# Two encoder layers on one core: later reciprocals, a later place for the maxima's transposes, and one output stage moved to the causal attention

### What does this kernel compute?

```python
x = x + attn0(layernorm(x), qkvw, qkvb, ow, ob)          # full softmax attention
x = x + layernorm(x) @ dequantize(q_scales, q_vals).T + bias
x = x + attn1(layernorm(x), wq, wk, wv, wo)              # rotary positions, causal softmax
x = x + ffn1(layernorm(x), k0, s0, k1, s1, k2, s2)       # three products with weights of +1 and -1

# both attentions
scores = einsum("bhqd,bhkd->bhqk", q, k) * scale         # (attn1: where(causal, scores, -1e30))
probs = softmax(scores, axis=-1)
out = einsum("bhqk,bkhd->bqhd", probs, v).reshape(B, T, C) @ wo
```

### What does the change do?

Four things. The reciprocal of a quad's sums is taken at slot 4v+10 instead of 4v+8 and stored at 4v+11 instead of 4v+9, for all quads but the 56th and the last three. The transposes of the maxima stood ahead of the slot's fillers and units; they now stand behind the fillers and behind the first k tile (three passes) of the slot's first unit, if that is no T. The third batch's first output stage (O, T and F of layer 0) begins at slot 125 instead of 113, where the causal part is, and the stages beside the causal attention take up to nine passes a slot (9.5 in the last) instead of 7 to 9; two layer-1 stages take K 2 and K 3 ahead of V 2. Fillers no longer take the extra bank before the causal part.

```diff
+LATE1 = [("T", 0), ("T", 1), ("T", 2), ("T", 3), ("Q", 0), ("Q", 1), ("V", 0), ("K", 0), ("K", 1),
+         ("V", 1), ("Q", 2), ("Q", 3), ("K", 2), ("K", 3), ("V", 2), ("V", 3)]
...
-    (POST0, 0, 2, 1, 113, 0), (PRE1, 1, 2, 0, 125, 8),
-    (POST0, 0, 3, 1, 138, 7), (PRE1, 1, 3, 0, 138, 8.5),
-    (POST1, 1, 0, 1, 170, 8), (POST1, 1, 1, 1, 202, 8), (POST1, 1, 2, 1, 234, 9),
+    (POST0, 0, 2, 1, 125, 9), (LATE1, 1, 2, 0, 125, 9),
+    (POST0, 0, 3, 1, 138, 9), (LATE1, 1, 3, 0, 138, 9),
+    (POST1, 1, 0, 1, 170, 9), (POST1, 1, 1, 1, 202, 9), (POST1, 1, 2, 1, 234, 9.5),
...
-        u = next(u for u in starts if u.slot >= s)
+        u = next(u for u in starts if u.slot >= s and (u.bank != MORE_BANK or s > CAUSAL))
...
-SUMS_AT = {4 * v + (5 if v == QUADS - 1 else 7): v for v in range(QUADS)}
-RECS_AT = {4 * v + (6 if v == QUADS - 1 else 8): v for v in range(QUADS)}
-RECS_OUT_AT = {4 * v + (7 if v == QUADS - 1 else 9): v for v in range(QUADS)}
+def sums_slots(v):
+
+
+    if v == QUADS - 1:
+        return 5, 6, 7
+    return (7, 8, 9) if v == QUADS - 9 or v > QUADS - 4 else (7, 10, 11)
+
+
+SUMS_AT, RECS_AT, RECS_OUT_AT = ({4 * v + sums_slots(v)[i]: v for v in range(QUADS)} for i in range(3))
...
-                    if s % QT == 2 and 0 <= s + 2 < STEPS:
-                        max_transpose((s + 2) // QT)
                     if s in FILL_AT:
                         filler(*FILL_AT[s])
+
+                    turn = s % QT == 2 and 0 <= s + 2 < STEPS
                     for idx, begin, end in CHUNKS[s]:
-                        dense(UNITS[idx], begin, end)
+                        if turn and UNITS[idx].kind != "T":
+                            dense(UNITS[idx], begin, begin + 1)
+                            begin = begin + 1
+                        if turn:
+                            max_transpose((s + 2) // QT)
+                            turn = False
+                        if begin < end:
+                            dense(UNITS[idx], begin, end)
+                    if turn:
+                        max_transpose((s + 2) // QT)
```

### Where does the old version spend its time?

The page is one execution under the profiler, slowest core; times in us unless marked ns, Lnnn a source line. Parts: engine busy times, 40 slices in busy tenths (PEclk is TensorE's granted clock), DMA queues, the critical chain, the costliest instruction groups (busy, mean ns, idle before and its releaser), DMA issues.

```text
span 1277.9 us, 20200 instructions
## 1 busy us (share of the span) xinstructions
PE 1203.8 (94%) x6929; PEld 672.9 (53%) x6929; DVE 943.8 (74%) x1476; ACT 656.1 (51%) x1273; POOL 413.1 (32%) x586
## 2 busy tenths in 40 slices
PE   6999999999999999999999998999989999979978
PEld 5545555555545445454455554555545555545546
DVE  5675767667977778777688878998878698667333
ACT  3165655655655555556455444544435645635513
POOL 1142622013421243113421344454353533433310
PEclk9999999999999999999899999999989999989989
DMA  6746557476335653255433556444573363442220
GB/s 213 234 139 205 148 164 200 130 240 172 96 84 132 184 152 85 60 160 173 129 97 74 145 161 188 95 116 130 156 203 78 102 168 70 118 119 68 78 83 33
DMA packets 136592, 171.92 MB, mean 135 GB/s; under 512 B 31124, under 2 KB 61460, under 8 KB 136492
## 3 DMA queue, kind: packets, MB, share of 16 engines
q1 hardware_dynamic: 136492, 170.64, 48.2%
HBM read 92.94 MB, written 76.55 MB: 133 GB/s over the span
## 4 chain that ended last, share of the span: by engine, by line
PE 70%; DVE 13%; DMA 6%; issue 5%; ACT 2%; SPq 2%; POOL 1%; DVEq 0%; ACTq 0%
PE st L1225 12%; PE o L1242 11%; PE d L77 8%; PE d L78 7%; PE d L79 7%; PE s L1207 6%; DVE row_max L894 5%; DMA sums<-sums_dram 3%; PE s L1252 2%; DVE s L892 2%; PE s L77 2%; PE s L78 2%; PE s L79 2%; PE d L1284 1%; PE s L1326 1%
## 5 line engine op out<-in xcount | busy, mean ns | idle before, releaser
L1099 ACT ACTIVATE probs<-st 128x512 f32<-128x512 f32 (+1 forms) x768 | 405.1, 582 | 316.2 <-PE st L1225 315.3
L894 DVE TENSOR_REDUCE row_max<-s 128x2 f32<-128x1024 f32 (+3 forms) x512 | 517.6, 1019 | 57.3 <-PE s L1207 47.8
L1225 PE MATMUL st<-q_rows,k_rows 50*128 50x512 f32 (+3 forms) x1024 | 324.5, 415 | 10.2 <-DMA q_rows<-max_rows 5.0
L1207 PE MATMUL s<-k_rows,q_rows 48*128 48x512 f32 (+3 forms) x1024 | 293.7, 403 | 11.6 <-DVE row_max L894 11.0
L1225 PEld LDWEIGHTS st<-q_rows,k_rows 50*128 50x128 f32 x1024 | 145.3, 185 | 251.1 <-ACT probs L1099 166.8
L1242 PE MATMUL o<-probs,v_all 128*17 128x512 f32 (+3 forms) x2048 | 229.2, 519 | 0.7 <-POOL probs L834 0.6
L892 DVE TENSOR_TENSOR s<-s,const 128x256 f32<-128x256 f32 x256 | 108.6, 424 | 60.9 <-PE s L1207 60.4
L1207 PEld LDWEIGHTS s<-k_rows,q_rows 48*128 48x128 f32 x1024 | 136.9, 186 | 19.7 <-DVE row_max L894 15.0
L77 PE MATMUL d<-w_hi,xT_hi 128*128 128x512 f32 x216 | 93.2, 431 | 10.3 <-DVE xT_lo L1009 9.0
L833 POOL TENSOR_TENSOR gate<-zeros 128x1 f32<-128x1 f32 x128 | 25.8, 201 | 232.5 <-ACT probs L1099 154.2
L1092 ACT ACTIVATE probs<-st 128x256 f32<-128x256 f32 (+1 forms) x128 | 58.1, 487 | 79.7 <-issue 40.5
(11 more groups left out here) (172 smaller groups left out, 1742.8 us busy)
## 6 DMA issues: line engine op xcount, KB each, us to landing
q_rows<-qk_parts SPq DMA_DIRECT2D x128, 192.0 KB, 3.7
k_rows<-qk_parts SPq DMA_DIRECT2D x128, 192.0 KB, 4.6
qk_parts<-stage_hi SPq DMA_DIRECT2D x32, 512.0 KB, 2.8
qk_parts<-stage_lo SPq DMA_DIRECT2D x64, 256.0 KB, 3.6
att_dram<-o_rows SPq DMA_DIRECT2D x64, 256.0 KB, 2.8
qk_parts<-stage_hi SPq DMA_DIRECT2D x64, 256.0 KB, 3.6
xa<-in_L_attn_x SPq DMA_DIRECT2D x32, 256.0 KB, 4.5
tmp<-att_dram SPq DMA_DIRECT2D x31, 256.0 KB
```

What stands on the lines that cost most here:

```text
L894: dve.reduce_max(row_max[:, v % 2, qt, heads], scores(layer, i)[:, :, 0:n], AX_X)\
L1099: act.activation(probs[:, i % 2, h, q0:T], st_bank[h % 2][:, q0:T], ACT.Exp, scale=SCALE)\
L1207: mm = pe.matmul(scores(layer, i)[:, place, 0:n], q_rows[at:at + QK_ROWS, v % 3, pair, qt * P:(qt + 1) * P], k_rows[at:at + QK_ROWS, v % 3 ...
L1225: pe.matmul(st_bank[h % 2][:, into], k_rows[at:at + MAX_ROWS, v % 3, h // 2, k * P:(k + 1) * P], q_rows[at:at + MAX_ROWS, v % 3, h // 2, q ...
```

### How fast was the old version?

| | before |
| --- | --- |
| time, median of 3 | 1282.03 us |
| profiled execution: own time, span | 1279.69 us, 1277.9 us |
| mean granted clock of TensorE | 0.983 |
| TensorE busy | 1203.8 us (94%) |
| VectorE busy | 943.8 us (74%) |
| ScalarE busy | 656.1 us (51%) |
| GpSimd busy | 413.1 us (32%) |
| chain that ended last | PE 70%, DVE 13%, DMA 6%, issue 5% |

### What was expected?

TensorE, busy 94% of the span, was taken as the bound. 10 us of idle time and 6 us of clock, less 2 us for later rows, made 14 us; 3 us of balance made 17: about 1265 us, range 1247 to 1286.

### Faster or slower?

Slower: a run takes 3.4% more time than it did.

The changed kernel takes 1322.73 us (median of 4 runs, 1321.97 to 1326.09), the kernel before 1279.89 us beside it. The ratio is 1.0342, with a 95% interval of 1.0313 to 1.0371: 3.4% slower, some 43 us.

What follows compares the result with a forecast made beforehand.

Steps and rivals of the forecast that it cites:

- the balance with the emptied slots: Causal half: nine passes a slot should replace some fillers with real work; 3 us gained.
- the moved passes: The moved stage's 104 passes leave unmasked slots for causal ones; TensorE limits both, so they cost what they save.
- The prediction's fear: Slots 113 to 124, emptied and given about 36 new fillers, may be bound by ScalarE and VectorE instead.
- later reciprocals: VectorE, causal half: taking the reciprocal two slots later removes waits of 4.6 us whole; part of 10 us idle removed.
- the clock: TensorE, causal half: clock shortfall costs 5.2 + 3.6 us in two stretches; 6 us counted as regained.
- the transposes behind a k tile: TensorE, causal half: they hide part of the 8.0 us that transposes wait for maxima.
- 2 us for later rows: Maxima's rows land later, where TensorE already waits 5.0 us; 2 us taken off the gain.
- The way to the other side: Causal slots lengthen, emptied ones don't shorten, later rows stall TensorE, clock falls: about 1292 us; chance 0.10.

### Why was the prediction wrong?

The main cause of the measured outcome is the new schedule of the stages beside the causal attention, not the move that names the change. With the schedule alone the kernel is 3.0% slower, of 3.4% in all. Two things in it cost, in parts of like size: the projections K 2 and K 3 of two batches right behind Q 2 and Q 3, where V 2 stood between them, and nine passes a slot in the stages beside the causal attention instead of 7 to 9. With the old order put back, the schedule alone falls from 1.0299 to 1.0133 of the time before, and the whole change from 1.0342 to 1.0202 (1301.04 us). What is left of the schedule, 1.3%, is nine passes a slot together with the move. The order alone costs 1.1% in the kernel before, so by difference some 0.6 of the 3.0% comes only when both are there (each ratio is known to about 0.4 to 0.6%).

- **The prediction said nothing of the order of K 2, K 3 and V 2, and so put its cost at nothing. It is one of the two large steps missed.** The diff showed it. The products of a pair go to two slots of `tmp`, which ScalarE and GpSimd must empty before the next pair. With V 2 in between there was time. Without it VectorE waited 5.64 us for GpSimd's low parts, the maxima behind it came late, and TensorE stood 3.96 us. The stalls also lower the granted clock: between 680 and 1200 us it is 0.95 in the kernel with the schedule alone and 0.99 in that one with the old order, with 465.2 us and 479.7 us of busy time. The same order alone, put into the kernel before at its old shares, makes it 1.1% slower (1290.52 us against 1278.18), and one quad behind the same wait of 5.64 us takes 30.24 us instead of 16.17.

- **It said that nine passes a slot replace fillers with real work, so that the balance with the emptied slots gains 3 us. This is the other large step that failed.** The balance lost some 16 us, the 1.3% of the schedule with the old order. The next stage can't start before the attention of its batch has ended, so faster stages end early and leave empty slots, which fillers take. With nine passes alone the causal half has 184 filler passes instead of 132, and the kernel is 1.9% slower (1301.79 us against 1277.23). Even with the moved stage, fillers there fall only from 132 to 114, while the emptied quads get 44 instead of 12, about as many more as the prediction had counted.

- **It said that the moved passes cost in the causal half what they save in the unmasked one.** They nearly do, and the fillers around them tip it. The four quads of four slots that lose them give back 15.5 us of 76.3 (16.9 in the schedule alone), some of it one stall that was there before. In the causal half there are 92 passes more, about 21 us at 0.23 us from start to start. That loses some 5 us before any stall. The prediction's fear that an emptied slot is bound by other engines hardly came true: an emptied quad (four slots, 8 fillers) takes 13.4 us, one with 48 passes 21.45, or 0.20 us for each pass less. And the move is not the culprit: with the stage moved back in the changed kernel it still takes 1321.98 us, and among the kernels with nine passes and the old order the one with the move is probably the faster (1.0133, with an interval of 1.0093 to 1.0172, against 1.0192, with 1.016 to 1.0224). The moved work fills slots that else hold fillers: 126 of them instead of 184 in the causal half.

- **It said that later reciprocals free VectorE, and with the transposes and the clock win 14 us.** For the reciprocals the mechanism was right and the size was not. Reciprocals alone, two slots later, take 6.4 us off (1273.98 against 1280.38 us, ratio 0.9938). VectorE's wait for the sums fell from 34.3 us to 2.0 over the span. Part of what it gave was taken up by the next wait: between 680 and 1200 us TensorE waits 7.9 us for the maxima's rows instead of 5.0.

- **It said that the transposes behind a k tile hide a wait, less 2 us for later rows.** They cost: alone they make the kernel 0.75% slower (1290.65 us against 1280.38). Reciprocals and transposes together are thus a loss of some 4 us and not a gain of 14. In the unmasked half the first k tile must wait for its bank, 0.33 us in the quad followed, and the transposes had covered that wait with 0.40 us of work. What they hide in the causal half is taken back there: between 680 and 1200 us the transposes wait 1.9 us for maxima instead of 8.0, and the scores 13.8 us instead of 8.1. With this part alone the causal half is 541.9 us against 540.1. The 2 us for later rows didn't show in it, as TensorE waited 3.5 us for them instead of 5.0.

- **The way to the other side was named, with 1292 us and one chance in ten.** It had the ingredients that came (longer causal slots, maxima's rows that come late, a falling clock), but as a sum of small things, and the emptied slots did shorten, which it had ruled out. The measured 1322.73 us lay beyond it.

The parts, measured one by one against the kernel before, are +3.0% for the schedule, +0.75% for the transposes and -0.6% for the reciprocals, together about 3.1%, against 3.4% measured.

Open: how much of the 1.3% that remains with the old order is bare passes and how much is waits. With that schedule alone the causal half takes 27.9 us more for 94 passes more (about 22 us), and the emptied quads give back 16.9 us. Of its two longest waits, one of 3.99 us follows a reciprocal that waited 7.50 us for the sums, and one of 3.86 us is for the maxima's rows. Open too is why these rows come late: in the changed kernel three of the four long waits, 3.6 to 5.1 us, go with a slow landing (4.3 to 5.5 us behind the issue, 1.3 us in 28 of 32 quads) and one with rows that SyncE issued 6.4 us after they were ready, and no run took a transfer out of their way. A move at the old shares wasn't measured; in the plan the third batch's last output stage would then end behind the attention's last slot.

### What carries over to other kernels?

When units are reordered in a software pipeline, look at each unit's small buffers downstream, and count the slots between two uses of one buffer: a unit that seems only to wait its turn may be what gives another engine time to empty it. A higher share of side work a slot helps only if the next side work can start sooner; else it ends early and fillers take the rest. A wait that another instruction hides is not seen among the waits, so moving that instruction can uncover it.

### What did the runs show of the hardware?

In the trace of the changed kernel TensorE runs at half the pace for a while behind a long stall. Its windows around the wait of 5.08 us (us, busy time and instructions of each engine, granted clock, DMA share, GB/s) show 0.08 us of work in 5.16 us, and then a granted clock of 0.52 for 5.7 us:

```profile
819.00:824.16 5.16, 0.08 (x3) 0.01 (x2) 1.07 (x2) 0.00 (x0) 1.44 (x1) 0.87 0.64 232
824.16:829.87 5.71, 5.71 (x23) 3.71 (x24) 3.19 (x5) 3.11 (x6) 1.70 (x3) 0.52 0.86 234
829.87:835.00 5.13, 5.13 (x30) 2.78 (x29) 3.28 (x7) 2.26 (x5) 2.78 (x4) 1.00 0.36 110
```

In the chain of waits the matmuls of a unit start 0.43 us apart, and from 829.87 us again 0.23 us:

```profile
827.81 0.43 PE s L78
...
829.87 0.23 PE s L77
830.10 0.23 PE s L78
```

These are the two levels of the clock, 1.2 and 2.4 GHz.

The Trainium skill's TensorE: Matmul & The Clock Gate, section Wait — 56ns, not 53.3ns?, gives 426.7 and 215.7 ns from start to start for 512 columns at the two levels; the trace agrees on the first and shows 0.23 us, a little more, for the second.

So a stall of 4 us costs more than its own length. The quad (four slots) with the wait of 3.96 us took 23.93 us, and the same quad of the changed kernel with the old order, with as many passes, 16.83: 7.1 us for 3.96 us and a second wait of 0.59 us.

A small transfer can take four times as long as usual to land. The last part of the maxima's rows landed 5.4 us behind its issue while the DMA engines were 96% busy (814 to 819 us), and 1.3 us in 28 of the 32 quads of that half.
